# Expert stage of a decoder: rows weighed by both gates by ScalarE ahead of the gather, slot table from bf16 one-hot matrices, first gather in the routing block

### Which function is being tuned?

```python
xn = layernorm(x) * gamma + beta            # 2048 tokens x 256
probs = clip(softmax(xn @ router_w.T), ...)  # 2048 x 8
gates, chosen = top_2(probs)
for eid in experts:                          # every token goes to its two experts
    rows = gate * xn                         # the gate weighs the expert's input
    hidden = silu(rows @ gate_w[eid].T) * (rows @ up_w[eid].T)
    out = out + hidden @ down_w[eid].T
x = layernorm(x + (x + out))
```

### Which lines change?

Every row is stored twice in DRAM, weighed by its first gate and by its second, by 32 ScalarE activations; a slot tile's rows are gathered by choice number, and GpSimd's multiplication and the buffer `tokens_in` are gone. The table no longer carries gates; its matrices are bf16 and both choices' places lie side by side. The prefix sum over experts is done in 3 wide additions. The expert of each slot is computed behind the matrices. The first gather is issued in the routing block.

```diff
-        row, tokens_in, rows_out = (flat[...] for i in (1, 2, 3))
+        row, rows_out = (flat[:, i * D + 3 * FF:(i + 1) * D + 3 * FF] for i in (1, 2))
-        xn_rows = nc.dram_tensor("xn_rows", (N, D), F32).ap()
+        gated_rows = nc.dram_tensor("gated_rows", (2 * N, D), F32).ap()
+        gated = [scratch, xn]
+        def fetch(pool, g):
+            nc.gpsimd.tensor_copy(tile_source[:], column(source, g)).then_inc(source_ready, 1)
+            pool.wait_ge(source_ready, g + 1)
+            apart(pool, core.pool_waited)
+            nc.gpsimd.indirect_dma_start(row, None, gated_rows,
+                                         bass.IndirectOffsetOnAxis(ap=tile_source[:], axis=0)).then_inc(gathered, 16)
...
 # sync
-                    sp.dma_start(xn_rows...[:, tiles, :], xn[:, tiles, :]).then_inc(xn_written, 16)
+                for i in range(2):
+                    for g in range(GROUPS_OF_TILES):
+                        sp.wait_ge(gated_ready, i * GROUPS_OF_TILES + g + 1)
+                        sp.dma_start(gated_rows[i * N:(i + 1) * N, :]...[:, tiles, :],
+                                     gated[i][:, tiles, :]).then_inc(gated_written, 16)
 # gpsimd
-                pool.wait_ge(in_tile_ready, 1)
-                for i in range(2):
-                    for part, value in enumerate((choice_iota[:, i], gate_parts[:, 0, i])):
-                        nc.gpsimd.tensor_tensor(tile_values[:, i, :, part, :], in_tile[:, i], of_tiles(value), ALU.mult)...
+                pool.wait_ge(gated_written, 16 * 2 * GROUPS_OF_TILES)
+                pool.wait_ge(sources_ready, 1)
+                fetch(pool, 0)
 # tensor
-                    for t in range(TILES):
-                        last = nc.tensor.matmul(ps_slots, at_place[:, t, :], tile_values[:, i, t, :, :], ...)
-                    last.then_inc(slots_ready, 1)
+                    for n in range(i * TILES, (i + 1) * TILES):
+                        last = nc.tensor.matmul(ps_choice, at_place[:, n, :], choice_values[:, n, :, :], ...)
+                last.then_inc(slots_ready, 1)
 # scalar
+                act.wait_ge(xn_tr_ready, TILES // BATCHED)
+                for i in range(2):
+                    act.wait_ge(gates_ready, i + 1)
+                    for t in range(TILES):
+                        last = nc.scalar.activation(gated[i][:, t, :], xn[:, t, :], ACT.Copy, scale=gates[:, i, t:t + 1])
+                        if t % GROUP == GROUP - 1:
+                            last.then_inc(gated_ready, 1)
 # vector
-                for x in range(1, EXPERTS):
-                    link(nc.vector.tensor_tensor(ends[:, x:x + 1], ends[:, x - 1:x], count[:, x:x + 1], ALU.add))
+                for n, distance in enumerate((1, 2, 4)):
+                    summed = reach[n + 1][:, LEFT:] if n < 2 else ends[:]
+                    link(nc.vector.tensor_tensor(summed, reach[n][:, LEFT:], reach[n][:, LEFT - distance:...], ALU.add))
-                one_hot(at_place[:], place_f[:, 0, :], place_iota, P).then_inc(places_ready, 1)
...
-                dve.wait_ge(slots_ready, 1)
-                one_hot(at_place[:], place_f[:, 1, :], place_iota, P).then_inc(places_ready, 1)
+                nc.vector.tensor_tensor(choice_values[:, :, 0, :], in_tile[:], of_tiles(tile_iota[:]), ALU.mult)
+                nc.vector.tensor_scalar(choice_values[:, :, 1, :], in_tile[:], place[:, 0:1], None, ALU.mult)...
+                for i in range(2):
+                    one_hot(at_place[:, i * TILES:(i + 1) * TILES, :], place_f[:, i, :], place_iota, P).then_inc(places_ready, 1)
 # loop, gpsimd
                 def step(g, t, u1, u2, u3):
-                    if t is not None:
-                        pool.wait_ge(gathered, 16 * (t + 1))
-                        need(pool, rows_tr_ready, t)
-                        nc.gpsimd.tensor_tensor(row, tokens_in, column(slot_gate, t)..., ALU.mult).then_inc(row_ready, 1)
-                    if g is not None:
-                        need(pool, row_ready, g)
-                        nc.gpsimd.tensor_copy(tile_token[:], column(token, g)).then_inc(token_ready, 1)
-                        nc.gpsimd.indirect_dma_start(tokens_in, None, xn_rows, ...).then_inc(gathered, 16)
+                    if g is not None and not at(g, 0):
+                        need(pool, rows_tr_ready, g)
+                        fetch(pool, g)
                     if u3 is not None:
                         pool.wait_ge(down_copied, u3 + 1)
                         ...                     # the scatter of tile u3 = g - 4, unchanged
 # loop, tensor
-                        pe.wait_ge(row_ready, t + 1)
+                        pe.wait_ge(gathered, 16 * (t + 1))
```

More of the change, by code:

```diff
@@ L2104, in stage_experts @@
     BATCHED = BANK // D
+    LEFT = EXPERTS // 2
+    CHOICE_PARTS = 2
     GROUPS_OF_TILES = TILES // GROUP
@@ L2113, in stage_experts @@
         order = core.sb(ctx, "ex_order", [P, EXPERTS])
-        picks = [core.sb(ctx, f"ex_pick{i}", [P, TILES, EXPERTS]) for i in range(2)]
+        picks = core.sb(ctx, "ex_picks", [P, 2, TILES, EXPERTS])
         work = core.sb(ctx, "ex_work", [P, TILES, EXPERTS])
@@ L2120, in stage_experts @@
         ones = core.sb(ctx, "ex_ones", [P, P], BF16)
-        count = core.sb(ctx, "ex_count", [P, EXPERTS])
         count_int = core.sb(ctx, "ex_count_int", [P, EXPERTS], I32)
         ends = core.sb(ctx, "ex_ends", [P, EXPERTS])
+        reach = [core.sb(ctx, f"ex_reach{i}", [P, LEFT + EXPERTS]) for i in range(3)]
         starts = core.sb(ctx, "ex_starts", [P, EXPERTS])
@@ L2131, in stage_experts @@
         place = core.sb(ctx, "ex_place", [P, 1])
[L2132 to L2136, removed]
+        tile_iota = core.sb(ctx, "ex_tile_iota", [P, 2 * TILES])
+        unused, choice_f = (core.sb(ctx, f"ex_{n}", [P, SLOT_COLUMNS]) for n in ("unused", "choice_f"))
+        choice, source = (core.sb(ctx, f"ex_{n}", [P, SLOT_COLUMNS], I32) for n in ("choice", "source"))
+        tile_choice, tile_source = (core.sb(ctx, f"ex_tile_{n}", [P, 1], I32) for n in ("choice", "source"))
         front_ctx = ExitStack()
-        tile_values = core.sb(front_ctx, "ex_tile_values", [P, 2, TILES, 3, SLOT_COLUMNS], F32R)
-        at_place = core.sb(front_ctx, "ex_at_place", [P, TILES, P], F32R)
+        choice_values = core.sb(front_ctx, "ex_choice_values", [P, 2 * TILES, CHOICE_PARTS, SLOT_COLUMNS], BF16)
+        at_place = core.sb(front_ctx, "ex_at_place", [P, 2 * TILES, P], BF16)
         gamma_row, beta_row = (core.sb(front_ctx, f"ex_{n}_row", [P, D]) for n in ("gamma", "beta"))
         past = core.sb(front_ctx, "ex_past", [P, SLOT_COLUMNS, EXPERTS])
-        in_tile = core.sb(front_ctx, "ex_in_tile", [P, 2, TILES, SLOT_COLUMNS])
+        in_tile = core.sb(front_ctx, "ex_in_tile", [P, 2 * TILES, SLOT_COLUMNS], BF16)
         xn_tr = [core.sb(front_ctx, f"ex_xn_tr{i}", [P, BATCHED, KD, P]) for i in range(2)]
@@ L2146, in stage_experts @@
         act_gate, hidden = (flat[:, D + i * FF:D + (i + 1) * FF] for i in range(2))
-        row, tokens_in, rows_out = (flat[:, i * D + 3 * FF:(i + 1) * D + 3 * FF] for i in (1, 2, 3))
+        row, rows_out = (flat[:, i * D + 3 * FF:(i + 1) * D + 3 * FF] for i in (1, 2))
         hidden_tr = flat[:, D + 2 * FF:D + 3 * FF].rearrange("p (k t) -> p k t", k=KF)
-        xn_rows = nc.dram_tensor("xn_rows", (N, D), F32).ap()
+        gated_rows = nc.dram_tensor("gated_rows", (2 * N, D), F32).ap()
         choice_rows = nc.dram_tensor("choice_rows", (2 * N + P, D), F32).ap()
@@ L2156, in stage_experts @@
         loaded, masks_step, masks_ready, scaled_ready = sem("loaded"), sem("masks_step"), sem("masks_ready"), sem("scaled_ready")
-        xn_written, in_tile_ready, places_ready = sem("xn_written"), sem("in_tile_ready"), sem("places_ready")
-        low_values_ready = sem("low_values_ready")
-        values_ready, slots_ready = sem("values_ready"), sem("slots_ready")
+        in_tile_ready, places_ready = sem("in_tile_ready"), sem("places_ready")
+        choice_values_ready, slots_ready, sources_ready = sem("choice_values_ready"), sem("slots_ready"), sem("sources_ready")
+        gates_ready, gated_ready, gated_written = sem("gates_ready"), sem("gated_ready"), sem("gated_written")
         dve_step, rstd_ready, xn_ready = sem("dve_step"), sem("rstd_ready"), sem("xn_ready")
@@ L2163, in stage_experts @@
         ranks_ready, gathered = sem("ranks_ready"), sem("gathered")
-        row_ready, token_ready, choice_ready = sem("row_ready"), sem("token_ready"), sem("choice_ready")
+        source_ready, choice_ready = sem("source_ready"), sem("choice_ready")
         rows_tr_ready, rows_hi_ready, rows_lo_ready = sem("rows_tr_ready"), sem("rows_hi_ready"), sem("rows_lo_ready")
@@ L2173, in stage_experts @@
         offset_ready = sem("offset_ready")
-        LOADS, MASKS = 3, 7
+        LOADS, MASKS = 3, 10
         ps_route = core.ps_q[:, 0:ROUTES]
@@ L2178, in stage_experts @@
         ps_count = ps_rank[:, TILES, :]
```

(106 more changed lines are left out.)

### What did one profiled run look like?

The page is one execution under the profiler, slowest core; times in us unless marked ns, Lnnn a source line. Parts: engine busy times, 40 slices in busy tenths (PEclk is TensorE's granted clock), DMA queues, the critical chain, the costliest instruction groups (busy, mean ns, idle before and its releaser), DMA issues. The chain is left out here.

```text
span 1420.8 us, 25057 instructions
## 1 busy us (share of the span) xinstructions
PE 1197.0 (84%) x8059; PEld 873.5 (61%) x8060; DVE 881.0 (62%) x1545; ACT 743.3 (52%) x2046; POOL 608.3 (43%) x664
## 2 busy tenths in 40 slices
PE   7888589575999999999899999998984368999970
PEld 4544367454667767776666777665763357777750
DVE  2588799773445555563445566665886656677745
ACT  2598457334556556655555566652661035555532
POOL 1155457557436223322633322101664336666635
PEclk9999799797899999999999999999996569999995
DMA  9100000010010010001010001005401001111105
GB/s 303 27 1 0 0 1 2 1 30 16 16 30 16 16 30 16 16 1 31 15 25 17 5 16 45 1 1 224 133 1 45 23 19 49 44 48 48 48 33 178
DMA packets 36136, 56.04 MB, mean 39 GB/s; under 512 B 6528, under 2 KB 27392, under 8 KB 36032
## 3 DMA queue, kind: packets, MB, share of 16 engines
q1 hardware_dynamic: 32288, 44.47, 10.5%
q0 software_dynamic: 3744, 10.23, 2.2%
HBM read 34.90 MB, written 9.31 MB: 31 GB/s over the span
## 5 line engine op out<-in xcount | busy, mean ns | idle before, releaser
L2016 DVE TENSOR_REDUCE ga_neg_top<-ps 128x1 f32<-128x128 f32 (+7 forms) x256 | 181.9, 752 | 195.2 <-PE ps L1786 194.8
L1897 ACT ACTIVATE ga_e<-ps,ga_neg_top 128x128 f32<-128x128 f32 (+7 forms) x256 | 188.2, 743 | 7.5 <-DVE ga_neg_top L2016 6.8
L1906 ACT COPY ga_e_tr<-ps 128x512 f32<-128x512 f32 (+3 forms) x192 | 92.0, 479 | 174.6 <-PE ps L1795 172.1
L1795 PE MATMUL ps<-ident,ga_e 128*128 128x128 f32 x1152 | 165.1, 279 | 0.8 <-DVE ga_e_tr L2024 0.8
L1811 PE MATMUL ps<-ga_e_tr,ga_v 128*64 128x256 f32 x1152 | 151.7, 391 | 4.1 <-ACT ga_att L1914 4.1
L1795 PEld LDWEIGHTS ps<-ident,ga_e 128*128 128x128 f32 x1152 | 123.3, 142 | 28.0 <-ACT ga_e L1897 14.7
L2024 DVE COPY ga_e_tr<-ps 128x128 f32<-128x128 f32 (+3 forms) x192 | 105.8, 551 | 35.1 <-PE ps L1795 34.8
L2528 DVE TENSOR_TENSOR ex_w_lo<-ex_gate_up,ex_w_hi 128x1024 fp32r<-128x1024 f32 x78 | 92.7, 1229 | 42.1 <-ACT ex_w_hi L2493 42.0
L1971 POOL TENSOR_TENSOR ga_q_lo<-shared,ga_q_hi 128x1024 fp32r<-128x1024 f32 x15 | 35.5, 2370 | 175.5 <-ACT ga_q_hi L1887 175.5
L2493 ACT CAST ex_w_hi<-ex_gate_up 128x1024 fp32r x78 | 77.9, 1046 | 50.5 <-PEq L2189 35.0
L1811 PEld LDWEIGHTS ps<-ga_e_tr,ga_v 128*64 128x64 f32 x1152 | 72.4, 136 | 48.9 <-issue 23.3
(11 more groups left out here) (330 smaller groups left out, 2738.7 us busy)
## 6 DMA issues: line engine op xcount, KB each, us to landing
shared<-shared SPq DMA_DIRECT2D x80, 128.0 KB, 2.4
ex_gate_up<-in_ex_gate_up SPq DMA_DIRECT2D x1, 8192.0 KB, 24.3
ex_down<-in_ex_down SPq DMA_DIRECT2D x1, 4096.0 KB, 35.7
x_tr<-in_x_tr SPq DMA_DIRECT2D x4, 512.0 KB, 7.3
x_nat<-in_x SPq DMA_DIRECT2D x1, 2048.0 KB, 11.7
xn_rows<-x_tr SPq DMA_DIRECT2D x8, 256.0 KB, 2.1
x_tr<-choice_rows SPq DMA_DIRECT2D x8, 256.0 KB, 4.9
shared<-choice_rows SPq DMA_DIRECT2D x8, 256.0 KB, 5.5
```

What stands on the lines that cost most here:

```text
L1795: last = nc.tensor.transpose(ps_tr[n % 2][:, (kb - k0) * P:(kb - k0 + 1) * P], e[half][t % 2][:, kb * P:(kb + 1) * P], core.ident[:])
L1897: nc.scalar.activation(e[half][t % 2][:, 0:blocks(t) * P], ps_scores(t, half), ACT.Exp, bias=neg_top[t % 2][:, half:half + 1], accum_out=s ...
L1906: nc.scalar.copy(e_tr[g % 2][:, k0:k1, half, t % 2 * P:(t % 2 + 1) * P], ps_tr[n % 2][:, 0:(k1 - k0) * P].rearrange("p (k t) -> p k t", t= ...
L2016: nc.vector.tensor_reduce(neg_top[t % 2][:, half:half + 1], ps_scores(t, half), AX.X, ALU.max, negate=True).then_inc(top_ready, 1)
```

### How fast was the old version?

| what | value |
|---|---|
| time, median of 3 | 1420.37 us |
| profiled execution: own time, span | 1422.48 us, 1420.8 us |
| busy over the span | PE 84%, DVE 62%, ACT 52%, POOL 43% |
| 1075.98 to 1110.20, norm and router | PE 20.14 us, DVE 24.10, granted clock 0.50 |
| 1110.20 to 1145.13, choices and slot table | PE 8.51, DVE 23.74, ACT 0.31, POOL 8.15, clock 0.50 |
| 1151.50 to 1186.00, first tiles of the loop | PE 29.91, clock 0.85 |
| 1186.00 to 1360.00, the loop | PE 168.15, DVE 124.19, ACT 98.82, POOL 115.76, clock 1.00 |
| 1380.00 to 1420.80, last block | PE 0.00, DVE 20.19, POOL 19.90 |

### What did the forecast say?

The prediction took two serial resources to bound the slot-tile loop, GpSimd without a pause and TensorE nearly full. Sum: 1420 - 11 (front) + 64 (later scatter) and a few us for the clock: 1478 us, range 1450 to 1515.

### Did it help?

The edit cost 4.5% of the run time.

The changed kernel is slower: 1485.59 us (median of 4, 1484.11 to 1486.38) against 1420.38 us, ratio 1.045 with a 95% interval of 1.0422 to 1.0478. The forecast was 1478 us, range 1450 to 1515.

A forecast was written before the change was run, and what follows sets the result against it.

The forecast's parts named there:

- The prediction's step: Slot-tile loop: scatter of g-4, queued behind gather g, issued 3.9 us later per two tiles, 1.95 per tile, +64 us.
- a few us for the clock: Slot-tile loop: if TensorE's clock falls as it idles, the loop loses more, a few us.
- TensorE's idle time: Slot-tile loop: TensorE, nearly full before, would idle about 1.9 us per tile.
- The front: Before the loop: choices ready about 12 us earlier, first gather near 1135 instead of 1146.85, -11 us.
- The rival named in the prediction: Loop: GpSimd's shorter round keeps the scatter early, 5.5 us per tile, front's gain stands, 1408 us; faster 0.09.

### Why was the prediction right?

**The main cause.** The kernel was forecast 58 us slower and became 65 us slower (1485.59 against 1420.38 us), because the loop's scatter was put behind a wait for TensorE. In each GpSimd step the gather of slot tile g comes first, and with a single row buffer it waits until TensorE has transposed row g-1; the scatter of tile g-4 stands behind it and is held up too (the hold). ScalarE copies the next expert output only when that scatter has landed, then casts the next weights, VectorE forms their low parts and the hidden product, and TensorE's hidden transposes wait for the product. This is shown. With only the order in the step swapped, scatter ahead of gather, the changed kernel took 1398.3 us, 87 us less. With only the wait for row g-1 put into the kernel before, it took 1501.23 us against 1421.28 us.

**The size of the loop's loss.** The prediction's step: the scatter is issued 3.9 us later per two tiles, 1.95 per tile over some 33 tiles, +64 us, and a few us for the clock. From the first to the last row transposes the loop took 288.9 us against 215.2, +73.7. Three sizes were off.

- The hold was sized with a scatter of 1.52 us on GpSimd; in the changed loop the held scatters took about 1.00. From one start of row transposes that this chain held up to the next such start (1327.67 to 1341.97 in the lines below), two tiles at full clock took 14.3 us against 11.1 before, 3.2 in place of 3.9: about 52 us over 33 tiles.
- The clock cost more than "a few us": 9 of the tiles had their gate and up matmuls partly at half clock, hidden transposes to row transposes 4.85 us instead of 3.27. The kernel before has one such tile, so the difference is about 13 us. With the scatter put ahead of the gather there was none: this loss came with the hold.
- Left out was GpSimd's index copy ahead of the gather. In 8 of the 39 tiles it waited for VectorE (last section) and took 0.90 to 1.09 us in place of the usual 0.18 to 0.20, and the chain behind it ran 0.8 us later: from the start of the copy to the hidden transposes 11.22 us (1295.73 to 1306.95) against 10.40 (1328.29 to 1338.69). That is some 6 us in all.

These three make about 71 of the 73.7 us. Two tiles at the two clocks, in the timeline of TensorE after the change (L2474 down, L2451 hidden transposes, L2461 gate and up, L2468 row transposes):

```profile
1318.52 1.99 PE L2474 MATMUL ps<-ex_down,shared 128*128 x8 [1.18 <-ACT shared L2506]
1322.83 0.66 PE L2451 MATMUL ps<-ident,shared 128*128 128x128 f32 x4 [2.32 <-DVE shared L2533]
...
1324.31 1.05 PE L2461 MATMUL ps<-ex_w_hi,ex_rows_lo 128*128 128x512 f32 x2
1325.16 1.05 PE L2461 MATMUL ps<-ex_w_hi,ex_rows_hi 128*128 128x512 f32 x2
...
1327.67 0.38 PE L2468 MATMUL ps<-ident,shared 128*128 128x128 f32 x2
```

```profile
1334.39 1.99 PE L2474 MATMUL ps<-ex_down,shared 128*128 x8 [1.19 <-ACT shared L2506]
1338.69 0.66 PE L2451 MATMUL ps<-ident,shared 128*128 128x128 f32 x4 [2.31 <-DVE shared L2533]
...
1339.66 0.63 PE L2461 MATMUL ps<-ex_w_lo,ex_rows_hi 128*128 128x512 f32 x2
...
1341.97 0.38 PE L2468 MATMUL ps<-ident,shared 128*128 128x128 f32 x2
```

Both came after the same two waits, of 1.2 and 2.3 us; in the first the pairs take 1.05 us from 1324.31 to about 1326.9, in the second 0.63. The granted clock was 0.65 from 1322.80 to 1327.70, a mean over both levels, and 1.00 from 1338.60 to 1342.00. The Trainium skill, TensorE: Matmul & The Clock Gate, Part 1, names two states of the clock that one will see, 1.2 and 2.4 GHz; the trace agrees, with pairs of 1.05 and 0.63 us and others only at a tile's first pair and where the level changed.

**TensorE's idle time.** It was forecast as 1.9 us per tile. It came, in most of the loop, as two waits per two tiles, one of 1.2 to 1.7 us ahead of the down matmuls and one of 2.3 us ahead of the hidden transposes: the same sum, 3.5 to 4.0 us per two tiles, in another shape. The chain binds every second tile, so row transposes follow each other by 5.15 and 9.15 us in turn at full clock, and by 5.5 and 11.2 where the long index copy and half clock came in.

**The front.** Forecast: choices ready about 12 us earlier, the gather near 1135, -11 us. The slot table was ready at 1131.68 instead of 1145.13, the gather started at 1132.93 instead of 1146.85, and the first row transposes 14.4 us earlier, of which 1.0 us was gained ahead of the change: -13.4 us, somewhat better. ScalarE's weighing took 0.40 us per 256 columns (6.47 us for 16) and was done 6 us before the table.

**Left out of the sum.** The time from the last row transposes to the end grew from 54.4 to 58.8 us: one more held output copy stood behind the last row transposes, at 1426.76; it waited 5.68 us for the scatter, and TensorE waited 1.59 and 2.31 us behind it. Together: +73.7 - 14.4 + 4.4 = +63.7, against 63.8 between the spans. That the total came within 8 us of the forecast is partly luck: a hold forecast too long stood against a clock, an index copy and an end of the loop that were forecast too small or not at all.

**The rival named in the prediction** was a GpSimd round short enough to keep the scatter early, a loop that stays at 5.5 us per tile and 1408 us. It needs the hold to be absent, and the hold was there. With the hold gone, by the scatter put ahead of the gather, the rest of the change gives still more than that: 1398.3 us, 1.65% under the kernel before, and 5.43 us per tile against 5.66. There GpSimd waits for TensorE (16.9 us from 1200 to 1330), where before it went round without a pause, so it no longer paces the loop. The change's parts were worth about 23 us, in the profiled executions 14.9 ahead of the loop and 9.0 in it; its wait cost 87.

### What carries over to other kernels?

Where an engine issues transfers in program order, ask of each wait that a change adds what stands behind it in that queue, and who waits for that; here a load waited for a buffer, and the store behind it, needed by three other engines, waited too. Write the chain from one wait to the next round of the same wait, and divide its length by the number of tiles it reaches over: 14.3 us over two tiles is 7.15 per tile, the same work over three 4.8, less than TensorE's own 5.4. The Trainium skill, Trainium Kernel Development and Optimization, Best Practices, advises to double-buffer so that transfers overlap with work; here that took the loop to 5.41 us per tile, and putting the store ahead of the load with a single buffer took it to 5.43.

### What did the runs show of the hardware that was not expected?

Equal waits of TensorE need not cost the same. With 1.2 us of waiting ahead of the down matmuls and 2.3 ahead of the hidden transposes, one tile of the changed loop ran partly at half clock and another at full clock: 4.84 and 3.28 us from hidden to row transposes. After 1.65 to 1.76 us ahead of the down matmuls six of seven such tiles ran partly at half clock, after 0.68 to 1.21 us three of ten.

GpSimd's copy of one index column (128x1) waited for VectorE. The copy ahead of the gather took 0.18 or 0.19 us in 37 of the 39 tiles of the kernel before, but with the scatter put ahead of the gather only 5 of 39 took 0.18 to 0.20, the others up to 1.23. In the five profiles 102 copies of an index column took over 0.27 us; every one ran beside a subtraction of VectorE for the weights' low parts (L2526 here) and ended 0.03 to 0.05 us after that subtraction did, as here, where the two subtractions end at 1285.24 and the copy at 1285.28. No run moved the subtraction to test it.

```profile
1282.88 2.36 DVE L2526 TENSOR_TENSOR ex_w_lo<-ex_gate_up,ex_w_hi 128x1024 fp32r<-128x1024 f32 x2 [0.94 <-ACT ex_w_hi L2491]
...
1284.25 1.03 POOL L2195 COPY ex_tile_source<-ex_source 128x1 int32 x1 [0.71 <-PE ps L2468]
```
